# A recommendation tower on one core: one-hot rows three to an operation, and first-layer chunks in another order

### Which function is being tuned?

```python
e = jnp.stack([tbl_f[ids[:, f]] for f in range(26)], axis=1)
combined = jnp.concatenate([e, r_dense_x[:, None, :]], axis=1)
interact = jnp.einsum('bfd,bgd->bfg', combined, combined)
z = interact[:, TRIU_I, TRIU_J]
h = jnp.concatenate([z, r_dense_x], axis=1)
h = jnp.maximum(h @ W_top1 + b_top1, 0.0)
h = jnp.maximum(h @ W_top2 + b_top2, 0.0)
y = h @ W_top3
```

### What was edited?

VectorE's six one-hot rows of each of the first seven tables are made by two operations of three rows in place of six of one row, and the semaphore counts follow: the first matmul of each three waits for all three rows. On TensorE, chunk 2 of tile 1 moves from before to after the products of tile 2, chunk 1 of tile 2 moves ahead of the transposes of block (3, 2), and chunk 2 of tile 2 ahead of the last tile's first products. ScalarE's relus are moved to match. A row of warm-up matmuls is cut from six to three and put ahead of the transposes of block (2, 0).

```diff


 WARM, WARM_IDS, WARM_ROWS = 5, 3, 4
-WARM_SECOND = 6
+WARM_SECOND = 3
 N1, N2 = 512, 256
 C1 = N1 // P

@@ -435,11 +435,11 @@
             copy(found[:, K, 2 * P:], lookup_bank(K - 1)[:, 2 * P:]).then_inc(s_found, 1)
             act.wait_ge(s_found, K)
             ahead(act, copy, 2).then_inc(s_xp, 1)
-            z_copies(act, copy, 1, (0, 1), s_main_a, s_za, [partial(relus, 0, (0, 1)), partial(xt_block, act, copy, 2, 1)],
-                     [partial(relus, 0, (2, 3))])
-            relus(1, (0, 1, 2))
+            z_copies(act, copy, 1, (0, 1), s_main_a, s_za, [partial(relus, 0, (0,)), partial(xt_block, act, copy, 2, 1)],
+                     [partial(relus, 0, (1, 2, 3))])
+            relus(1, (0, 1))
             ahead(act, copy, 3).then_inc(s_xp, 1)
-            z_copies(act, copy, 2, (0, 1), s_main_a, s_za, [partial(relus, 1, (3,))])
+            z_copies(act, copy, 2, (0, 1), s_main_a, s_za, [partial(relus, 1, (2, 3))])
             xt_block(act, copy, 3, 1)
             relus(2, (0, 1))
             z_copies(act, copy, LAST, (0, 1), s_main_a, s_za, [partial(relus, 2, (2, 3)), partial(xt_block, act, copy, LAST, 3)])
@@ -469,9 +469,11 @@
                 if k >= 2:
                     dve.wait_ge(s_look, k - 1)
                 for n in range(TURNS):
-                    for c in range(ROWS_TURN * n, ROWS_TURN * (n + 1)):
-                        dve.tensor_tensor(hot[:, k % 2, c, :], dve_ids(k), row_no[:, c:c + 1].to_broadcast([P, B]), ALU.is_equal
-                                          ).then_inc(s_hot, 1)
+                    c = ROWS_TURN * n
+                    dve.tensor_tensor(hot[:, k % 2, c:c + ROWS_TURN, :],
+                                      dve_ids(k).rearrange("p (o n) -> p o n", o=1).to_broadcast([P, ROWS_TURN, B]),
+                                      row_no[:, c:c + ROWS_TURN].rearrange("p (c o) -> p c o", o=1).to_broadcast([P, ROWS_TURN, B]),
+                                      ALU.is_equal).then_inc(s_hot, 1)
                     low_quarter(k, 2 * n)
                     low_quarter(k, 2 * n + 1)

@@ -542,7 +544,7 @@
         def _(pe):
             def spread(k):
                 if k >= 4:
-                    pe.wait_ge(s_hot, BY_DVE * (k - 3))
+                    pe.wait_ge(s_hot, TURNS * (k - 3))
                 if k == 3:
                     pe.wait_ge(s_off, BY_ACT)
                 pe.matmul(dve_ids(k), pick[:, k, :], ids_r[:, :], start=True, stop=True).then_inc(s_spread, 1)
@@ -557,8 +559,8 @@
                             pe.wait_ge(s_hi, 2 * k + 1 + c // HALF)
                         if (k, n, c) == (0, 0, ROWS_TURN):
                             stay_warm(1, WARM_ROWS)
-                        if n == 0 and c < BY_DVE:
-                            pe.wait_ge(s_hot, BY_DVE * k + c + 1)
+                        if n == 0 and c < BY_DVE and c % ROWS_TURN == 0:
+                            pe.wait_ge(s_hot, TURNS * k + 1 + c // ROWS_TURN)
                         if n == 0 and c == BY_DVE:
                             pe.wait_ge(s_last, k + 1)
                         if n == 1 and c % (ROWS_EACH // QUARTERS) == 0:
@@ -645,7 +647,7 @@
                 if k == K - 1:
                     pe.wait_ge(s_found, K - 2)
                     pe.wait_ge(s_hi, 2 * K)
-                    pe.wait_ge(s_hot, BY_DVE * (K - 1) + 1)
+                    pe.wait_ge(s_hot, TURNS * (K - 1) + 1)
                     pe.wait_ge(s_lo, QUARTERS * K)
                     last_lookup(0, P)
                     continue
@@ -686,9 +688,9 @@
             products(0, range(COUPLES - COUPLES // 4, COUPLES), *whole).then_inc(s_gram, 1)
             transposes(1, 4)
             last_lookup(P, B)
-            transposes(2, 0)
             pe.wait_ge(s_found, K - 1)
             stay_warm(0, WARM_SECOND)
+            transposes(2, 0)
             z_done(1)
             ready_for_products(1)
             products(1, range(COUPLES), *whole).then_inc(s_gram, 1)
@@ -705,22 +707,22 @@
             layer2_all(0)
             transposes(2, 3)
             ready_for_layer1(1)
-            chunks(1, (0, 1, 2))
+            chunks(1, (0, 1))
             transposes(2, 4)
             transposes(2, 5)
             ready_for_products(2)
             products(2, range(COUPLES), *whole).then_inc(s_gram, 1)
-            chunks(1, (3,))
+            chunks(1, (2, 3))
             transposes(3, 0)
             layer2_all(1)
             transposes(3, 1)
             ready_for_layer1(2)
-            chunks(2, (0,))
+            chunks(2, (0, 1))
             transposes(3, 2)
-            chunks(2, (1,))
+            chunks(2, (2,))
             ready_for_products(LAST, EARLY_BLOCKS)
             products(LAST, range(COUPLES), 1, LATE_COLS).then_inc(s_gram, 1)
-            chunks(2, (2, 3))
+            chunks(2, (3,))
             transposes(LAST, 3)
             layer2_all(2)
             transposes(LAST, 4)
```

### What did one profiled run look like?

How to read it: one execution, slowest core, us unless ns; L and a number is a source line. 1 busy time by engine, 2 the same in 40 slices (tenths; PEclk the granted TensorE clock), 3 DMA queues, 4 the chain that set the end, 5 groups by cost and what they waited for, 6 DMA issues and landing times.

```text
span 108.8 us, 2807 instructions
## 1 busy us (share of the span) xinstructions
PE 99.9 (92%) x1095; PEld 85.7 (79%) x1095; DVE 70.6 (65%) x190; ACT 73.7 (68%) x172; POOL 69.4 (64%) x80
## 2 busy tenths in 40 slices
PE   4999999999999989999799979969984999999991
PEld 4779866868777657899699978959964899989980
DVE  3199999999999999776970595530598207410501
ACT  5399889999989497756997597168596107730640
POOL 3777777767777777777777777677777677200000
PEclk9999999999999999999999999999999999999999
DMA  2999999999321211232212222112211222100000
GB/s 48 355 297 401 392 371 243 179 326 334 125 74 48 50 48 48 56 71 53 53 48 55 62 59 48 48 48 57 68 50 48 57 54 48 51 6 0 0 6 1
DMA packets 6497, 11.94 MB, mean 110 GB/s; under 512 B 2693, under 2 KB 3461, under 8 KB 6483
## 3 DMA queue, kind: packets, MB, share of 16 engines
q1 hardware_dynamic: 4163, 7.01, 20.9%
q0 software_dynamic: 2304, 4.72, 16.3%
q10 hardware_dynamic: 16, 0.02, 0.1%
HBM read 11.74 MB, written 0.00 MB: 108 GB/s over the span
## 4 chain that ended last, share of the span: by engine, by line
PE 63%; POOL 17%; issue 7%; DVE 6%; DMA 2%; POOLq 1%; ACT 1%; DVEq 0%
PE hid L566 24%; POOL rows L354 17%; PE gram L601 11%; PE hid L610 7%; PE tp L585 5%; PE gram L548 3%; PE hid L626 3%; DMA rows<-tbl,idx 2%; PE hid L630 2%; DVE zt L266 2%; PE hid L575 2%; PE tp L620 2%; PE hid L620 2%; DVE zt L274 1%; POOLq L116 1%
## 5 line engine op out<-in xcount | busy, mean ns | idle before, releaser
L354 POOL DMA_INDIRECT rows<-tbl,idx x72 | 68.5, 951 | 23.0 <-issue 21.3
L566 PE MATMUL hid<-hot,part 128*128 128x512 f32 x112 | 29.5, 411 | 0.3 <-ACT part L362 0.2
L473 DVE TENSOR_TENSOR hot<-gram,row_no 128x512 fp32r<-128x512 f32 x42 | 26.2, 677 | 2.7 <-PE gram L548 2.7
L362 ACT ACTIVATE zt<-gram 5x96 f32<-5x96 f32 (+8 forms) x80 | 18.2, 228 | 14.1 <-PE gram L601 13.2
L566 PEld LDWEIGHTS hid<-hot,part 128*128 128x128 f32 x112 | 21.0, 196 | 5.4 <-DVE hot L473 1.0
L610 PE MATMUL hid<-zt,w_sb 128*128 128x128 f32 x150 | 19.2, 280 | 2.2 <-ACT zt L362 1.6
L601 PEld LDWEIGHTS gram<-xt 128*64 128x64 f32 x640 | 19.3, 138 | 2.5 <-DVE xt L238 1.2
L601 PE MATMUL gram<-xt 128*64 128x52 f32 (+1 forms) x640 | 20.1, 223 | 1.2 <-DVE xt L238 1.0
L610 PEld LDWEIGHTS hid<-zt,w_sb 128*128 128x128 f32 x150 | 17.7, 192 | 3.0 <-ACT zt L362 1.8
L266 DVE COPY zt<-gram 14x96 f32<-14x96 f32 (+3 forms) x32 | 8.2, 257 | 14.6 <-PE gram L601 14.3
L362 ACT ACTIVATE xt<-found 128x1280 f32<-128x1280 f32 (+2 forms) x8 | 13.2, 1685 | 0.1
(11 more groups left out here) (42 smaller groups left out, 67.2 us busy)
## 6 DMA issues: line engine op xcount, KB each, us to landing
tbl<-picked_tables SPq DMA_DIRECT2D x8, 512.0 KB, 8.3
w_sb<-w SPq DMA_DIRECT2D x5, 256.0 KB, 12.9
rows<-tbl,idx POOLq DMA_INDIRECT x72, 2.6
w_sb<-w SPq DMA_DIRECT2D x1, 512.0 KB, 14.7
found<-x_p SPq DMA_DIRECT2D x1, 256.0 KB, 6.6
zt<-dot SPq DMA_DIRECT2D x16, 0.1 KB
w_sb<-w SPq DMA_DIRECT2D x1, 128.0 KB, 10.7
b_sb<-b SPq DMA_DIRECT2D x1, 128.0 KB, 11.6
```

What stands on the lines that cost most here:

```text
L354: pool.indirect_dma_start(rows[:, t % 2, row_of(p), :], None, tables[f][:, :], bass.IndirectOffsetOnAxis(ap=idx[:, t, f:f + 1], axis=0),). ...
L362: return act.activation(dst, src, ACT.Copy)
L473: dve.tensor_tensor(hot[:, k % 2, c, :], dve_ids(k), row_no[:, c:c + 1].to_broadcast([P, B]), ALU.is_equal).then_inc(s_hot, 1)
L566: last = pe.matmul(lookup_bank(k), part[:, i, n, c, :], hot[:, i, c, :], start=n == 0 and c == 0, stop=n == 1 and c == ROWS_EACH - 1)
```

### What were the times without the change?

| | before |
|---|---|
| time, median of 3 runs | 110.89 us (110.52 to 112.07) |
| profiled execution, its time | 110.72 us |
| profiled execution, its span | 108.8 us |
| TensorE (matmuls) busy | 99.9 us, 92% |
| TensorE's weight loads busy | 85.7 us, 79% |
| VectorE busy | 70.6 us, 65% |
| ScalarE busy | 73.7 us, 68% |
| GpSimd busy | 69.4 us, 64% |
| granted TensorE clock | 1.00 |

### What happened to the run time?

The kernel now needs 3.2% more time.

The changed kernel took 114.79 us (median of 4 runs, 113.32 to 115.25), the kernel before 110.83 us (4 runs, 110.52 to 112.07): a ratio of 1.0317, 95% interval 1.0249 to 1.0385. It is slower. The profiled execution took 115.25 us at a mean granted clock of 0.97, the slowest of the four runs, and the ratio, which goes by fast runs, leaves it out; before it was 110.72 us at 1.00.

The account below looks back on a forecast made before the run. The prediction took TensorE, with hardly a gap, and GpSimd's 72 gathers to set the end. Lookups and warm-up matmuls counted 0, the moved tile 2 chunk 0.56 us, capped near 0.6: 110.89 - 0.6 = 110.3 us, between 109.2 and 111.5.

Parts of the forecast that it names:

- The size of the three-row operation: VectorE's lookups: 1749 ns for three rows against 2031 ns singly, at most 0.28 us for each of 14 operations.
- I count this as 0: Lookups: VectorE's saving of at most 3.9 us gains nothing, as TensorE's list of waits has no VectorE one-hot in it.
- the two things that set the end: TensorE, which has hardly a gap, and the 72 gathers that GpSimd issues one after another until about 92 us.
- One chunk of tile 2: TensorE at 84.5 us: one chunk runs ahead of the wait for a block's rows instead of behind it, saving 0.56 us.
- The filled gap: Tile 1's chunk behind the products may fill as much of the 1.6 us z-copy wait, but adds nothing.
- the dropped warm-up matmuls: TensorE: the three dropped matmuls stand ahead of a wait, so dropping them counts as 0.
- The cap on the gain: After the last gather: rows land perhaps half a microsecond before the 95.80 us transpose; at most about 0.6 us comes off.
- The named way to slower: Lookups wait for whole triples, 1.07 us later; if VectorE's lead is less in three tables, about 113.5 us; over 2% slower: 0.07.

### Why was the prediction wrong?

The forecast was 110.3 us, between 109.2 and 111.5 us, and no difference over 2%; the kernel took 114.79 us. The main cause is one step: VectorE's saved time in the lookups was counted as 0 because TensorE did not wait for it, and this saving moved VectorE's subtractions onto the gathers that GpSimd issues, the last of which began 2.9 us later.

- **The size of the three-row operation was right.** Forecast 1749 ns, measured 1749 ns. Half a table became only 0.16 us shorter, below the 0.28 us that the forecast allowed at most, since the records of single rows overlap: three lasted 1.87 us together and not 3 x 677 ns. Also right: TensorE did not wait for groups of three rows. The lookups of the first seven tables ended about 1.2 us sooner than before (40.95 instead of 42.15 us).
- **"I count this as 0" failed.** VectorE's saving changed when its operations run. Half a table went from 2.495 to 2.336 us, and 2.495 us had been twice the 1.248 us at which gathers follow each other. Out of step, the subtractions of table and high part, whose two inputs both lie in SBUF, held six gathers after the first by 0.15 to 1.23 us each, 3.38 us in all, where before two were held by 0.41 us together. The last gather began at 95.04 instead of 92.14 us. The prediction named the gathers as one of the two things that set the end, and took their pitch as given. With the three-row operations alone the kernel took 114.03 us (ratio 1.0305), block (3, 2) of the last tile was transposed 3.08 us later, and that is the whole 3.1 us by which it was slower. Padded with small operations to a half table of 2.50 us, the changed kernel took 111.80 us; with the subtraction's second input taken from PSUM, at the short period, 112.09 us, and no gather was held.
- **A chunk was mis-sized.** One chunk of tile 2 was to run in a wait instead of behind it and save 0.56 us, half of the 1.12 us read for ten first-layer matmuls. But an fp32 matmul is two records in this profile, so the ten records were one chunk, and it costs 1.12 us. The wait that it was to fill was 0.5 us. With the moves alone TensorE got through that chunk at 85.33 us, later than the 84.58 us at which it had begun the transposes before.
- **The filled gap gave nothing back.** That the chunk moved behind the products of tile 2 would add nothing was forecast and held: the wait for the z copies fell from 1.61 to 0.65 us, but these copies set when the chunks of tile 2 begin, 82.83 us with the moves alone and 82.71 us before. The chunk saved behind the last tile's first products was mostly lost again, which the forecast had not seen: the second layer waited 0.75 us for relus that ScalarE runs only after eight z copies. And the moved order brought a 16 KB read of instructions in front of the packets of the last gather of block (3, 2), for which TensorE waits, and that gather landed after 3.55 instead of 2.56 us. Where 0.6 us was to come off, the moves alone cost 1.3 us (112.20 us, ratio 1.0136). That the dropped warm-up matmuls cost 0 was not shown either: with the moves and eight of them instead of three the ratio was 1.0057 (1.0015 to 1.0098).
- **The two losses do not add.** Three-row operations alone 1.0305, moves alone 1.0136, both 1.0317 (1.0249 to 1.0385), and the intervals do not part the first from the last. Both act on when block (3, 2) of the last tile can be transposed, and where its rows come 3 us late, there is room for a chunk ahead of it; that reason is argued from the traces and was not run by itself. How the moves lose clock is seen in one execution alone, the slowest: TensorE waited 2.2 us in three pieces ahead of the products of tile 2, where it had waited 1.0 us before, the granted clock of 72 to 80 us was 0.79 instead of 1.00, and the products took 5.40 instead of 3.94 us, part of them at 1.2 GHz instead of 2.4 GHz. Of the four runs the one at a mean clock of 1.00 took 113.32 us, the two at 0.985 took 114.74 and 114.84 us, and the one at 0.97 took 115.25 us. With the three-row operations alone the mean clock was 0.97 to 0.985 too, but in the trace of that kernel it fell earlier (0.91 at 51 to 57 us, 1.00 at 72 to 80 us), and TensorE still waited 0.93 us for the rows of block (3, 2).
- **The cap on the gain was read too low.** The rows of the last gather were put half a microsecond ahead of the last transpose at 95.80 us. It begins at 92.14 us, and by the 2.6 us that gathers take to land, its rows are there about 1.1 us ahead (an estimate from these rows). As nothing came off, the cap never mattered.
- **The named way to slower was the wrong one.** 113.5 us was near, but for a wait for whole groups of three that no trace of the changed kernel shows.

### What carries over to other kernels?

Where GpSimd's gathers pace the end, look up in the timelines what VectorE runs while each gather begins, and above all its operations with two inputs in SBUF: a steady pitch may only mean that two periods stand in step, which a change of VectorE's speed can end. A faster engine off the critical path is not worth 0 until it is clear what its new timing meets. Count records against instructions before a price is divided by them, and when work moves ahead of a wait, compare its length with the wait, and see what ends the wait.

### What did the runs show of the hardware?

- A gather's issue of 0.94 us was held when a VectorE operation with two SBUF inputs had begun before it and still ran about 0.13 us after the issue began. The hold lasted from there to the end of that operation or of others right behind it: 0.15 us where one subtraction ended 0.28 us after the issue's start, 0.60 us where a pair ended 0.73 us after it, 1.23 us where four ended 1.35 us after it. One that ended 0.09 us after the start held nothing, nor did one that began behind the gather; beginning 0.01 us behind it, the subtraction itself took 0.44 instead of 0.41 us. The Trainium skill, SBUF — State Buffer, "Who interferes with whom", has the rule that such an instruction contends with a GpSimd instruction that reads SBUF, since its second input comes through the read interface that both share. Here the gather reads its row numbers (`idx`) from SBUF. By that rule one input from PSUM should end it, and the trace agrees: 0.94 us beside four such subtractions. The same section of the Trainium skill tells of a probe in which `tensor_tensor` did not stall a DMA, and infers that descriptor generation needs only the write interface; here indirect ones were held, and the measurement decides.
- The comparisons that make the one-hot rows, with one input from PSUM, held no gather in any of these kernels.
- Two periods near a ratio of two can stand in step by themselves: in the kernel before, the first held gather (1.17 us at 6.86 us) was put behind a subtraction, and from the next pair on every second one passed through the gap between two. With single rows, the moves and eight warm-up matmuls, every second gather from 9.25 us on began about 0.01 us ahead of a pair instead, and the subtractions held none.
- A 16 KB read of instructions lasted 1.16 us with the moves alone, and one of the sixteen packets of the gather that met it moved only when the read was done; that gather landed 1.0 us later (3.55 instead of 2.56 us). With five more warm-up matmuls ahead of it the read fell at 78.20 instead of 83.57 us.
